# Self attention's operands, maxima and scores in two halves of the heads, with a new list of steps

**Trace summary.** One profiled execution on the slowest core, in us unless ns is written; L12 is line 12 of the kernel. 1 busy time (PEld: TensorE's weight loads), 2 busy tenths in 40 slices (PEclk: granted clock), 3 DMA queues, 4 the chain that ended last, 5 costly groups with the idle time before them and its releaser, 6 DMA issues.

```text
span 597.6 us, 9850 instructions
## 1 busy us (share of the span) xinstructions
PE 480.6 (80%) x3446; PEld 344.1 (58%) x3459; DVE 372.5 (62%) x922; ACT 227.3 (38%) x374; POOL 166.2 (28%) x192
## 2 busy tenths in 40 slices
PE   2979679788686876966868769888898899999895
PEld 2746347546455634643644546765576666767794
DVE  5498686597686777869769678475772230512276
ACT  1333235134234325304303625534463344465542
POOL 6532133114005005003335420300035435000272
PEclk9979789798989898877689998999988999999899
DMA  9960301312402303221141350226011135120121
GB/s 226 368 190 27 79 4 37 73 29 42 109 2 67 96 15 67 56 54 36 34 126 47 84 133 14 67 57 145 24 29 54 61 93 133 29 72 19 32 67 36
DMA packets 79598, 43.86 MB, mean 73 GB/s; under 512 B 17688, under 2 KB 75840, under 8 KB 79296
## 3 DMA queue, kind: packets, MB, share of 16 engines
q1 hardware_dynamic: 73568, 37.47, 24.5%
q0 software_dynamic: 1792, 3.67, 2.1%
q10 hardware_dynamic: 4192, 2.10, 1.5%
HBM read 24.05 MB, written 19.17 MB: 72 GB/s over the span
## 4 chain that ended last, share of the span: by engine, by line
PE 46%; DVE 20%; DMA 19%; SPq 7%; issue 4%; ACT 2%; ACTq 1%
PE big L1006 21%; PE small L1006 18%; DMA ks<-k_d_S 7%; SPq L347 6%; DMA xs<-x 4%; DVE negm_s L753 4%; DMA kc<-k_d_C 3%; PE big L1264 3%; DMA k_d_S<-parts_s 3%; PE small L1053 2%; DMA k_d_C<-parts_c 2%; DVE l0m L701 1%; SPq L362 1%; DVE parts_s L726 1%; DVE pr L702 1%
## 5 line engine op out<-in xcount | busy, mean ns | idle before, releaser
L753 DVE TENSOR_REDUCE negm_s<-big 128x4 f32<-128x1024 f32 (+1 forms) x48 | 56.8, 1220 | 36.1 <-PE big L1006 35.7
L1006 PE MATMUL big<-ks,qs 96*128 96x512 bf16 (+1 forms) x128 | 49.8, 408 | 30.2 <-DMA ks<-k_d_S 29.4
L518 POOL TENSOR_SCALAR_AFFINE_SELECT pt<-pt 128x512 f32<-128x512 f32 x64 | 41.9, 662 | 89.3 <-ACT pt L581 87.8
L1006 PE MATMUL small<-fold_w,hidT 128*128 x352 | 52.9, 299 | 9.9 <-issue 5.4
L1006 PEld LDWEIGHTS small<-fold_w,hidT 128*128 128x128 f32 x352 | 46.4, 204 | 19.8 <-issue 19.5
L581 ACT ACTIVATE pt<-big 128x768 f32<-128x768 f32 x64 | 48.4, 810 | 16.0 <-PE big L1006 15.9
L1006 PE MATMUL big<-w_sb,rowsT 128*128 x88 | 46.2, 607 | 5.4 <-issue 4.7
L524 POOL TENSOR_TENSOR pr<-pr,l0s 128x1024 f32<-128x1024 f32 x16 | 30.4, 1904 | 51.0 <-DVE l0s L709 51.0
L1006 PE MATMUL big<-mask_q,identb 128*128 128x256 bf16 x128 | 42.5, 338 | 0.0
L1006 PEld LDWEIGHTS big<-ks,qs 96*128 96x128 bf16 x128 | 15.5, 121 | 46.0 <-DMA ks<-k_d_S 32.2
L753 DVE TENSOR_REDUCE negm_c<-big 128x16 f32<-128x1024 f32 x16 | 19.3, 1219 | 33.6 <-PE big L1006 33.5
(11 more groups left out here) (237 smaller groups left out, 1020.9 us busy)
## 6 DMA issues: line engine op xcount, KB each, us to landing
qs<-q_d_s SPq DMA_DIRECT2D x8, 384.0 KB, 4.4
ks<-k_d_S SPq DMA_DIRECT2D x16, 192.0 KB, 5.0
qc<-q_d_c SPq DMA_DIRECT2D x8, 384.0 KB
x_rows<-x_d SPq DMA_DIRECT2D x22, 128.0 KB, 2.2
y_d<-y_rows SPq DMA_DIRECT2D x22, 128.0 KB, 1.9
w_sb<-w SPq DMA_DIRECT2D x1, 2048.0 KB, 15.5
x_d<-hid SPq DMA_DIRECT2D x2, 1024.0 KB, 17.2
q_d_s<-parts_s SPq DMA_DIRECT2D x8, 192.0 KB, 2.1
```

Source lines behind the costliest of these rows:

```text
L518: nc.gpsimd.affine_select(out=blocks, in_=blocks, compare_op=ALU.is_ge, fill=0.0, base=0, pattern=[[0, 2], [0, 2], [1, P]], channel_multip ...
L753: nc.vector.reduce_max(dst, big[n % NB][:, :].rearrange("p (h k) -> p h k", k=keys), AX.X, negate=True).then_inc(big_free[n % NB], 1)
L1006: return nc.tensor.matmul(out_, lhsT, rhs, start=start, stop=stop)
```

**Starting point.**

- median of 3: 595.76 us (595.42 to 597.09)
- profiled execution, its own time: 599.33 us
- its span: 597.6 us
- mean granted TensorE clock: 0.912
- TensorE matmuls busy: 480.6 us (80%)
- VectorE busy: 372.5 us (62%)
- ScalarE busy: 227.3 us (38%)
- GpSimd busy: 166.2 us (28%)
- HBM traffic: 72 GB/s over the span

**Computes.**

```python
x = _L0_xattn_ref(x, ctx_1024, ...)          # rms norm, 16 heads of 64, residual
x = _layernorm(x + _attn(x, x, x, sa_wq, sa_bq, ..., True), ln1_g, ln1_b)
x = _layernorm(x + _attn(x, encoder_output, encoder_output, ca_wq, ca_bq, ..., False), ln2_g, ln2_b)
x = _layernorm(x + _moe(x, router_w, router_b, e_w1, e_b1, e_w2, e_b2), ln3_g, ln3_b)

def _attn(...):
    Q = (q_in @ wq + bq).reshape(Bq, Sq, H, HD)
    Kp = (k_in @ wk + bk).reshape(Bq, Sk, H, HD)
    V = (v_in @ wv + bv).reshape(Bq, Sk, H, HD)
    scores = jnp.einsum('bqhd,bkhd->bhqk', Q, Kp) / jnp.sqrt(jnp.float32(HD))
    if causal:
        scores = jnp.where(mask, scores, -jnp.inf)
    a = jax.nn.softmax(scores, axis=-1)
    o = jnp.einsum('bhqk,bkhd->bqhd', a, V).reshape(Bq, Sq, Dm)
    return o @ wo + bo
```

**Change tried.** Self attention's six units of maxima are ordered by half of the heads (one unit for the first 128 queries and two for the second 128 of four pairs, then the same for the other four pairs). The stacked loads (SY), the transposes and splits of the maxima (SX) and the loads of their rows (SZ) are steps of a half, with semaphores for each half, so that the scores of a half wait for their own rows alone. Loads of a half move half the bytes and are twice as many: six stacked loads in place of three, two stores of maxima in place of one, four loads of rows in place of two. A half's stacked load waits for the previous group's last scores of that half. The value projection, which followed the projection of queries and keys, becomes a step of its own (SU) that the list can put later. Cross attention keeps its form. STEPS, whose text is replaced throughout, is a new order of all steps of all groups; the first lines are shown.

```diff
-FW0 KK0 LR0 KV0 LN0 KK0.1 KV0.1 LX0 LR1 LS0 LE0 LS0.1 LP0 KV1 LE0.1 LN1 LP0.1 KK2 KV1.1 LX1 LR2 LT0 LS1 LT0.1
-LN2 LE1 LV0 LV0.1 LX2 LR3 LP1 SP0 SQ0 SF0 LS1.1 SY0 KK2.1 LE1.1 KV2 LT1 KV2.1 LN3 LP1.1 LS2 LE2 SM0 SM0.1 SM0.2
-SM0.3 LT1.1 SM0.4 SM0.5 SX0 LV1 LP2 LX3 SZ0 LR4 LS2.1 LV1.1 SE0 LE2.1 BP0 KV3 SE0.1 KV3.1 SV0 SE0.2 SV0.1 SE0.3
...
+LR0 LN0 FW0 BP0 KV0 KK0 LX0 LR1 KK0.1 LN1 KV0.1 KV1 LX1 LR2 LS0 LE0 LS0.1 LP0 LN2 LE0.1 LP0.1 KK2 KK2.1 LX2
+KV1.1 LR3 LN3 LT0 LS1 LT0.1 LS1.1 LX3 LE1 LE1.1 LP1 LV0 LV0.1 SP0 LP1.1 KV2 LR4 SQ0 KV2.1 SF0 LT1 SU0 LS2 LE2
+LT1.1 LS2.1 LP2 LN4 LV1 LE2.1 LP2.1 KK4 LV1.1 KV3 SY0 SY0.1 SM0 SM0.1 LT2 SM0.2 SM0.3 KV3.1 SX0 SM0.4 SM0.5 SZ0
+SP1 LS3 SQ1 SX0.1 SZ0.1 SF1 LT2.1 LV2 LE3 SE0 LV2.1 SE0.1 LX4 SY1 LR5 LS3.1 SV0 SE0.2 KV4 LP3 SV0.1 SE0.3 LN5
...
-SMALL = {"FW": 8, "KV": 1, "LX": 1, "LV": 1, "SP": 1, "SQ": 2, "SX": 1, "SV": 1, "ST": 1, "SW": 1,
+SMALL = {"FW": 8, "KV": 1, "LX": 1, "LV": 1, "SP": 1, "SQ": 1, "SU": 1, "SX": 1, "SV": 1, "ST": 1, "SW": 1,
...
-        mparts = both(lambda a: sb("mparts_" + a, [H, 2, S], BF16))
+        mparts = {"S": sb("mparts_s", [H // 2, 2, 2, S], BF16), "C": sb("mparts_c", [H, 2, S], BF16)}
...
-        stacked = both(lambda a: sem("stacked_" + a))
-        m_stored = both(lambda a: sem("m_stored_" + a))
-        m_rows = both(lambda a: sem("m_rows_" + a))
+
+        stacked = {"S": [sem("stacked_s0"), sem("stacked_s1")], "C": [sem("stacked_c")]}
+        m_stored = {"S": [sem("m_stored_s0"), sem("m_stored_s1")], "C": [sem("m_stored_c")]}
+        m_rows = {"S": [sem("m_rows_s0"), sem("m_rows_s1")], "C": [sem("m_rows_c")]}
...
+            def half_pairs(a, h):
+                return slice(h * NP // 2, (h + 1) * NP // 2) if a == "S" else slice(0, NP)
+
+            def stack_parts(a, g, h):
 
                 sp.wait_ge(parts_stored[a], STORED * (g + 1))
 
                 if g > 0 and a == "S":
-                    wait_big_full(sp, BIG0["SE", g - 1, 3] + 1)
+                    wait_big_full(sp, BIG0["SE", g - 1, 2 * h + 1] + 1)
                 if g > 0 and a == "C":
                     wait_big_full(sp, BIG0["CE", g - 1, 1])
+                js = half_pairs(a, h)
                 q, k = (qs, ks) if a == "S" else (qc, kc.rearrange("p j (h t) -> p j h t", h=2))
-                sp.dma_start(q[0:KR, :, :], q_d[a][g].rearrange("(j r) s t -> (r s) j t", j=NP)).then_inc(stacked[a], 16)
+                sp.dma_start(q[0:KR, js, :], q_d[a][g].rearrange("(j r) s t -> (r s) j t", j=NP)[:, js]).then_inc(
+                    stacked[a][h], 16)
                 for h2 in range(2):
                     src = k_d[a][g].rearrange("(j h d) s t -> h (d s) j t", j=NP, h=2)[h2]
-                    sp.dma_start(k[KR // 2 * h2:KR // 2 * (h2 + 1), :, h2, :], src).then_inc(stacked[a], 16)
-
-            def store_maxima(a, g):
-                wait_small_free(sp, SMALL0[a + "X", g, 0])
-                sp.dma_start(m_d[a][g], mparts[a][:, :, :]).then_inc(m_stored[a], 16)
-
-            def maxima_rows(a, g):
-
-                sp.wait_ge(m_stored[a], 16 * (g + 1))
+                    sp.dma_start(k[KR // 2 * h2:KR // 2 * (h2 + 1), js, h2, :], src[:, js]).then_inc(stacked[a][h], 16)
+
+            def maxima_of(a, g, h):
+                return m_d[a][g, h * H // 2:(h + 1) * H // 2] if a == "S" else m_d[a][g]
+
+            def store_maxima(a, g, h):
+                wait_small_free(sp, SMALL0[a + "X", g, h])
+                src = mparts[a][:, h] if a == "S" else mparts[a][:, :, :]
+                sp.dma_start(maxima_of(a, g, h), src).then_inc(m_stored[a][h], 16)
+
+            def maxima_rows(a, g, h):
+
+                sp.wait_ge(m_stored[a][h], 16 * (g + 1))
                 for part in range(2):
-                    src = m_d[a][g, :, part, :].rearrange("(j h) t -> h j t", j=NP)
-                    sp.dma_start((qs if a == "S" else qc)[KR + 2 * part:KR + 2 * part + 2, :, :], src).then_inc(
-                        m_rows[a], 16)
+                    src = maxima_of(a, g, h)[:, part, :].rearrange("(j h) t -> h j t", h=2)
+                    sp.dma_start((qs if a == "S" else qc)[KR + 2 * part:KR + 2 * part + 2, half_pairs(a, h), :],
+                                 src).then_inc(m_rows[a][h], 16)
...
-                n = SMALL0["SQ", g, 0] + 1
+                n = SMALL0["SU", g, 0]
...
-            def max_parts(a, g):
-
-                n = SMALL0[a + "X", g, 0]
+            def max_parts(a, g, h):
+
+                n, rows = SMALL0[a + "X", g, h], H // 2 if a == "S" else H
+                part = mparts[a][:, h] if a == "S" else mparts[a]
                 wait_small_full(dve, n)
                 if g > 0:
-                    dve.wait_ge(m_stored[a], 16 * g)
-                step(nc.vector.tensor_copy(mparts[a][:, 0, :], small[n % NS][0:H, 0:S]))
-                nc.vector.tensor_tensor(mparts[a][:, 1, :], small[n % NS][0:H, 0:S], mparts[a][:, 0, :],
+                    dve.wait_ge(m_stored[a][h], 16 * g)
+                step(nc.vector.tensor_copy(part[:, 0, :], small[n % NS][0:rows, 0:S]))
+                nc.vector.tensor_tensor(part[:, 1, :], small[n % NS][0:rows, 0:S], part[:, 0, :],
                                         ALU.subtract).then_inc(small_free[n % NS], 1)
...
+                    h, k = divmod(i, 3)
+                    if k == 0:
+                        maximum(m, negm["S"][:, 0, 8 * h:8 * h + 8], P)
+                    else:
+                        maximum(m, negm["S"][:, 1, 8 * h + 4 * (k - 1):8 * h + 4 * k], 2 * P)
...
-                n += 1
+
+            def self_value_projection(g, n):
+                wait_small_free(pe, SMALL0["SP", g, 0])
                 bank = small_job(n)
...
             def self_max(g, i):
 
-                if i == 0:
-                    pe.wait_ge(stacked["S"], STACKED * (g + 1))
+                h, k = divmod(i, 3)
+                if k == 0:
+                    pe.wait_ge(stacked["S"][h], STACKED * (g + 1))
                     if g == 0:
                         pe.wait_ge(ones_ready, 2)
                 n = BIG0["SM", g, i]
                 unit = big_job(n)
-                t = 0 if i < 2 else 1
+                t = 1 if k else 0
                 keys, pairs = P * (t + 1), 4 // (t + 1)
                 for jj in range(pairs):
-                    j = jj + pairs * (i if i < 2 else i - 2)
+                    j = 4 * h + (2 * (k - 1) if k else 0) + jj
...
-                if i == 0:
-                    pe.wait_ge(m_rows["S"], 32 * (g + 1))
+                if i % 2 == 0:
+                    pe.wait_ge(m_rows["S"][i // 2], 32 * (g + 1))
...
+                if kind == "SU":
+                    self_value_projection(g, n)
                 if kind == "SM":
                     self_max(g, i)
                 if kind == "SX":
-                    wait_big_free(pe, BIG0["SM", g, 5])
-                    transposes(n, [negm["S"][:, t, :] for t in range(GT)], rows=H)
+                    wait_big_free(pe, BIG0["SM", g, 3 * i + 2])
+                    transposes(n, [negm["S"][:, t, 8 * i:8 * i + 8] for t in range(GT)], rows=H // 2)
```

More of the change, by code:

```diff
@@ L54 @@
 STEPS = """
-FW0 KK0 LR0 KV0 LN0 KK0.1 KV0.1 LX0 LR1 LS0 LE0 LS0.1 LP0 KV1 LE0.1 LN1 LP0.1 KK2 KV1.1 LX1 LR2 LT0 LS1 LT0.1
-LN2 LE1 LV0 LV0.1 LX2 LR3 LP1 SP0 SQ0 SF0 LS1.1 SY0 KK2.1 LE1.1 KV2 LT1 KV2.1 LN3 LP1.1 LS2 LE2 SM0 SM0.1 SM0.2
-SM0.3 LT1.1 SM0.4 SM0.5 SX0 LV1 LP2 LX3 SZ0 LR4 LS2.1 LV1.1 SE0 LE2.1 BP0 KV3 SE0.1 KV3.1 SV0 SE0.2 SV0.1 SE0.3
-LN4 LX4 SP1 LR5 KK4 LP2.1 SV0.2 SV0.3 SQ1 SF1 LT2 LT2.1 SO0 LS3 ST0 SW0 LE3 LV2 LP3 LV2.1 SY1 SM1 SM1.1 SM1.2
-LT3 SM1.3 SM1.4 SP2 SM1.5 LN5 KK4.1 SX1 SN0 KV4 KV4.1 LS3.1 CP0 CQ0 SZ1 CF0 SE1 CY0 LS4 SE1.1 LX5 LR6 SV1 SE1.2
@@ L60 @@
[L60 to L84, removed]
@@ L85 @@
-MG6 MD7.3 MU7.5 MC5 MD7.4 MU7.6 MD7.5 MO5 MU7.7 MC6 MD7.6 MD7.7 DN7 MO6 DO7
+LR0 LN0 FW0 BP0 KV0 KK0 LX0 LR1 KK0.1 LN1 KV0.1 KV1 LX1 LR2 LS0 LE0 LS0.1 LP0 LN2 LE0.1 LP0.1 KK2 KK2.1 LX2
+KV1.1 LR3 LN3 LT0 LS1 LT0.1 LS1.1 LX3 LE1 LE1.1 LP1 LV0 LV0.1 SP0 LP1.1 KV2 LR4 SQ0 KV2.1 SF0 LT1 SU0 LS2 LE2
+LT1.1 LS2.1 LP2 LN4 LV1 LE2.1 LP2.1 KK4 LV1.1 KV3 SY0 SY0.1 SM0 SM0.1 LT2 SM0.2 SM0.3 KV3.1 SX0 SM0.4 SM0.5 SZ0
+SP1 LS3 SQ1 SX0.1 SZ0.1 SF1 LT2.1 LV2 LE3 SE0 LV2.1 SE0.1 LX4 SY1 LR5 LS3.1 SV0 SE0.2 KV4 LP3 SV0.1 SE0.3 LN5
@@ new lines @@
+KV4.1 SV0.2 SY1.1 SM1 SM1.1 SM1.2 LT3 LE3.1 SV0.3 SU1 SX1 SM1.3 LX5 SO0 SP2 SM1.4 SM1.5 ST0 SQ2 LP3.1 SZ1 LV3
+SX1.1 SE1 SZ1.1 SW0 SF2 KK4.1 LT3.1 SN0 SV1 SE1.1 SY2 LS4 CP0 CQ0 CF0 SE1.2 LS4.1 SV1.1 LR6 SE1.3 LV3.1 SY2.1
+CY0 SM2 SM2.1 SV1.2 SM2.2 KK6 SV1.3 SX2 SZ2 SM2.3 SU2 SP3 SM2.4 SM2.5 SO1 KV5 KV5.1 LE4 LE4.1 SE2 SX2.1 SZ2.1
+CM0 SQ3 CM0.1 SE2.1 SF3 ST1 SV2 CX0 CZ0 SW1 SE2.2 SV2.1 LN6 SE2.3 LX6 KK6.1 LP4 LR7 SN1 SV2.2 SV2.3 CE0 CE0.1
+CP1 SY3 SY3.1 LP4.1 SM3 SM3.1 SO2 SM3.2 CV0 CV0.1 SM3.3 CQ1 SM3.4 SM3.5 LT4 SX3 SZ3 SX3.1 LT4.1 LN7 ST2 CF1 LS5
@@ new lines @@
+LE5 LS5.1 LE5.1 LV4 SZ3.1 LV4.1 LP5 SE3 SU3 CO0 SP4 LP5.1 CT0 SW2 CY1 SQ4 SE3.1 LT5 SF4 KV6 KV6.1 LT5.1 CM1
```

(49 more changed lines are left out.)

**Outcome.**

| | before | after |
|---|---|---|
| median | 595.59 us (594.12 to 597.09) | 546.35 us (545.02 to 546.46) |
| span of the profiled execution | 597.6 us | 544.7 us |
| mean granted TensorE clock | 0.912 | 0.959 |
| TensorE matmuls busy | 480.6 us | 457.6 us |
| span less that | 117.0 us | 87.1 us |

The account below looks back on a forecast made before the run. It took each 256-token group's round trip through HBM, with TensorE standing, as the bound. Gains of 15.6 and 3.4 less 9.8 gave 9.2 us, less about 1.5: some 7.8 us, so 588.0 us, range 577 to 599.

Parts of the forecast that it names:

- I give it nothing: The new list of steps for all groups: no profile row prices it, so it was counted as no gain.
- no engine is full: Self attention stretch: TensorE computes in 80% of its span, so shortening the round trip should show.
- The other side that the prediction named: In-order queue blocks on the second half's wait, or cross attention is delayed: about 600 us; slower given 0.20.
- 15.6 us for shorter loads: Stacked loads of self attention: the first half's load 1.95 us shorter, eight times, a gain of 15.6 us.
- 3.4 for the value projection: Its addition of 0.42 us leaves the chain ahead of the split in each group: a gain of 3.4 us.
- doubled small steps: Maxima transposed, split and sent twice per group: 1.23 us, eight times, a cost of 9.8 us if nothing hides it.
- the last trips: Last two of eight trips lie in or beside the stretch where expert units fill TensorE: about 1.5 us off the gain.
- near 3.3 us: First half's stacked load, against 5.25 us for all pairs; cross operands, with far fewer bytes, take 3.32 us.

**Why the prediction had the direction and missed the size.**

**The cause of the 49 us.** It is the new list of steps together with the halves, and neither without the other:

| time of the kernel | old list | new list |
|---|---|---|
| whole heads | 595.6 us | 625.2 us |
| halves | 591.4 us | 546.4 us |
| loads whole, maxima in halves | | 584.3 us |
| loads in halves, maxima whole | | 579.6 us |

With the halves in place, the list is worth 45 us; in the new list, the loads' halves are worth 38 us and the maxima's 33. (Where the maxima are whole, at 625.2 and 579.6 us, the new list had to be mended by hand, and those differences hold what the mending costs.) The list puts other groups' steps into each trip through HBM, and the halves provide what it needs: points at which a part can leave. TensorE's waits for the stacked operands fell from 29.4 to 1.4 us, those for cross attention's, whose code is the same, from 10.8 to 3.6, and VectorE worked for 94% of the time from 60 to 305 us, against 74%. All of TensorE's waits for DMAs fell from 51.8 to 21.8 us while its waits for VectorE stayed near where they were, 29.8 against 26.3 us. The halves in the old list took 20.5 us from the waits for DMAs as well, but there the waits for VectorE rose by 19.4 us: without the new order most of the time only moved.

**"I give it nothing."** The step that failed was to set the new list to zero because no row priced it; with the halves in place it measured 45 us. That no row prices a term is no reason to take it as zero. The profile did show how much was there to take: TensorE stood for 117 us of the span, VectorE for 225. The remark that no engine is full was right, and the next thought, how far a denser order could go before one is, was not made. VectorE is the one that filled. The other side that the prediction named, a queue that blocks or cross attention held up, did not come with the change: TensorE's wait for cross attention's operands fell to 3.6 us. With steps of the old list moved by hand cross attention was held up indeed, as told below.

**The sum of the code alone.** The sum took 15.6 us for shorter loads and 3.4 for the value projection, and gave 9.8 back for doubled small steps and 1.5 for the last trips: some 7.8 us. The load of a half was put near 3.3 us and measured 3.2, in part by luck: the 3.32 us were read from a load of 48 KB that goes out beside one of 384 KB, as large as self attention's, so they do not price half the bytes. With the parts of the change in the old list, 591.4 us against 597.0 beside it, 4 to 6 us came. The total is near, the terms are not: the wait for the loads fell by 20.2 us, the value projection as a step of its own, priced at a gain of 3.4 us, brought 11.1 us of new waits of TensorE for its addition on VectorE, and the waits for the maxima and their split rose by 8. And it was a sum for another kernel than the one that ran.

**What a half is for.** The prediction priced the half by its shorter load, 1.95 us eight times. In the new list its larger effect is when it can leave. The stacked operands have one buffer, and a whole load waits for the previous group's last scores. With the loads whole again in the new list, the load was issued 8.5 us after the split in the group compared, against 4.4 us for the changed kernel's first half, and landed in 5.2 us where a half takes about 3; in five of the eight groups it left 3 to 4 us later. TensorE waited 28.0 us over the span in place of 1.4. In the old list there was nothing of this to gain: its whole loads already left 4.3 to 5.8 us after the first store. This agrees with the Trainium skill, "DMA: Bandwidth & Descriptors", section "Rules for kernel authors", which advises to issue a DMA early, compute, and wait on it late; here the early issue needed a smaller piece.

**The doubled small steps, 9.8 us if nothing hides them.** They are there (VectorE is busy 378.3 us against 372.5), and in the new list they gain more than they cost: the maxima's trip, split in two, lies under the other half's maxima. With the maxima whole in the new list TensorE waited 22.7 us for their rows and the kernel took 33 us more.

**The value projection, 0.42 us a group.** It was counted for its addition in the chain alone. Its other use is to allow an order: the values have one buffer, so that as long as values are projected with queries and keys, the next group's operands can't start before the previous group's values are done; in the new list they do. That early start is not the cause by itself: moved by hand into the old list it took the wait for the operands from 29.4 to 3.9 us and the kernel to 600.5 us. Self attention's six stores then stood ahead of cross attention's on the same queue, whose wait rose from 10.8 to 15.9 us, and TensorE's waits for VectorE rose from 26.3 to 48.6 us. With the halves as well it was 609.4 us.

**The clock, left out altogether.** The sum counted waits by their length. But 23.0 of the 52.9 us that the span lost are the same matmuls in less time: the mean granted clock rose from 0.912 to 0.959 (about 17 of the 49 us by the estimate from 0.924, the mean clock before in 37 other executions). Behind five of the old kernel's eight waits for a load the next matmuls ran at a clock of 0.50 to 0.54, behind the other three at 0.70 to 1.00. Cutting only the bytes of the old kernel's loads, 22 us of trips, gave 30 us; giving TensorE idle work in the waits, with the trips left as they were, gave 5 to 6 us. The Trainium skill, "TensorE: Matmul & The Clock Gate", section "What's actually happening", says that the throttled state is the default and activity releases it; by that a wait can be paid a second time in the work behind it, and the trace agrees behind the five waits at 0.50 to 0.54 and not behind the two at 1.00.

**What stays open.** No list was searched for whole heads with the value projection apart; the 625 us are from a list that was only mended, so how much a search alone could have gained is not known. Nor was the old list searched again for the halves: where it puts the value projection TensorE waits 11.1 us for its addition, and part of the list's 45 us can be that place. Undoing the value projection's own step in the new list was not tried, since the list depends on it.

**What to carry to other kernels.**

A finer division of a step and a new order of the steps can be worth nothing one by one and much together: ask of a split what it lets start earlier, not only what it makes shorter, and when an order is searched anew, look at the idle time of the fullest engine for what it can be worth, instead of taking zero. Removing the longest wait by hand may only move the time, to the next trip on the same queue and to waits for another engine: sum the waits by what they are for, before and after. Count a TensorE wait for more than its length where the granted clock behind it is at its lower level.

**What the runs showed of the hardware.**

- Standing and clock went together over the eleven kernels, one execution each: from 87.1 us outside matmuls at a mean clock of 0.959, over 101.0 at 0.952 and 117.0 at 0.912, to 137.2 at 0.901. The kernels between do not keep to it strictly (119.1 us at 0.923).
- TensorE's busy time times its mean granted clock was 437 to 445 us in the ten kernels without added matmuls, while the busy time itself ran from 457.6 to 486.9 us.
- A stacked load of half the bytes landed in 3.2 us (old list in halves) where the whole took 5.0, and one of an eighth in 1.8 us: neither in proportion to the bytes nor a fixed time.
